# Grouped-query attention: score and value products on strips of 32, or on the whole array among zeros

## What was changed

The keys are set apart as before, and in addition GpSimd makes for each sequence four copies of its queries, in each of which only one strip is kept and the rest is zero (`queries_apart`). A score product then takes all 128 rows of both operands; the zeros drop the other strips. The values of a key-value head stand in a tile of 128 columns of which only its own strip is not zero, so the four value products of a sequence accumulate into one 128-row result instead of each writing its own 32 rows. The values are copied out of PSUM in four instructions a group instead of one. The first hunk repeats definitions that are there already, and removed blank lines are left out.

```diff
@@ -3046,7 +3053,8 @@
         kT = [st.sb(f"kT{b}", [128, TOK]) for b in range(2)]
         swapped = st.sb("halves_swapped", [128, TOK])
         kz = [st.sb(f"keys_apart{b}", [128, WAYS, T]) for b in range(2)]
-        v = [st.sb(f"v{b}", [T, U, KV_HEADS, STRIP]) for b in range(2)]
+        qz = [st.sb(f"queries_apart{b}", [128, KV_HEADS, T]) for b in range(2)]
+        v = [st.sb(f"v{b}", [T, U, KV_HEADS, 128]) for b in range(2)]
         p = [st.sb(f"probs{b}", [T, 8, T]) for b in range(4)]
         pT = st.sb("probsT", [T, 8, T])
         top, total, inv = (st.sb(n, [T, 4, 8]) for n in ("score_max", "prob_sum", "prob_inv"))
@@ -3071,9 +3079,6 @@
         def tokens(u):
             return slice(u * T, (u + 1) * T)
 
-        def lane(r):
-            return slice(STRIP * r, STRIP * r + STRIP)
-
         @block.sync
         def _(sp):
             w.prefetch(sp)
@@ -3089,6 +3094,7 @@
             nc.gpsimd.tensor_tensor(mask16[:, :, :], future.unsqueeze(1).to_broadcast([T, WAYS, T]), core.ones[0:T, 0:T].unsqueeze(1).to_broadcast([T, WAYS, T]),
                                     ALU.mult).then_inc(tables_ready.sem, 1)
             heads = core.constant("head_of_4_in_32").unsqueeze(2).to_broadcast([128, WAYS, T])
+            strips = core.constant("head_of_4").unsqueeze(2).to_broadcast([128, KV_HEADS, T])
 
             def scales(g):
 
@@ -3102,9 +3108,12 @@
 
             def set_apart(M):
                 if M % U == 0:
+                    pool.wait_ge(qT_ready.sem, qT_ready.at(M // U))
                     pool.wait_ge(kT_ready.sem, kT_ready.at(M // U))
                 if M >= 2:
                     pool.wait_ge(scores_made.sem, scores_made.at(0, 2 * (M - 2) + 1))
+                every = qT[M // U % 2][:, tokens(M % U)].unsqueeze(1).to_broadcast([128, KV_HEADS, T])
+                nc.gpsimd.tensor_tensor(qz[M % 2][:, :, :], every, strips, ALU.mult)
                 own = kT[M // U % 2][:, tokens(M % U)].unsqueeze(1).to_broadcast([128, WAYS, T])
                 nc.gpsimd.tensor_tensor(kz[M % 2][:, :, :], own, heads, ALU.mult).then_inc(kz_ready.sem, 1)
 
@@ -3253,17 +3262,14 @@
                 last.then_inc(out_made.sem, 1)
 
             def scores(N):
-                g, n = N // HALVES, N % HALVES
-                u = n // 2
+                n = N % HALVES
                 if N >= 2:
                     pe.wait_ge(shifted.sem, shifted.at(0, N - 2))
                 if n % 2 == 0:
                     pe.wait_ge(kz_ready.sem, kz_ready.at(0, N // 2))
-                if n == 0:
-                    pe.wait_ge(qT_ready.sem, qT_ready.at(g))
                 for b in range(2):
                     r = 2 * (n % 2) + b
-                    nc.tensor.matmul(s_ps[N % 2][0:T, b, 0:4 * T], qT[g % 2][lane(r), tokens(u)], kz[N // 2 % 2][lane(r), :, :].rearrange("p a t -> p (a t)"),
+                    nc.tensor.matmul(s_ps[N % 2][0:T, b, 0:4 * T], qz[N // 2 % 2][:, r, :], kz[N // 2 % 2][:, :, :].rearrange("p a t -> p (a t)"),
                                      start=True, stop=False)
                 for b in range(2):
                     last = nc.tensor.matmul(s_ps[N % 2][0:T, b, 0:4 * T], identity16[:, :], mask16[:, :, :].rearrange("p a t -> p (a t)"), start=False, stop=True)
@@ -3278,7 +3284,7 @@
                     pe.wait_ge(oT_ready.sem, oT_ready.at(0, m // 2 - 1))
                 for b in range(2):
                     r = 2 * (m % 2) + b
-                    last = nc.tensor.matmul(o_ps[lane(r), 0:4 * T], v[g % 2][:, u, r, :], pT[:, 4 * b:4 * b + 4, :].rearrange("p h t -> p (h t)"), start=True, stop=True)
+                    last = nc.tensor.matmul(o_ps[:, 0:4 * T], v[g % 2][:, u, r, :], pT[:, 4 * b:4 * b + 4, :].rearrange("p h t -> p (h t)"), start=(r == 0), stop=(r == KV_HEADS - 1))
                 last.then_inc(attended.sem, 1)
 
             for N in range(SLOTS + LATER + 2):
@@ -3332,7 +3338,10 @@
 
             def copy_values(g):
                 act.wait_ge(v_made.sem, v_made.at(g))
-                nc.scalar.copy(v[g % 2][:, :, :, 0:DH8], out_ps[0:T, 0:U * KV_HEADS * DH8].rearrange("p (u r d) -> p u r d", u=U, r=KV_HEADS)).then_inc(v_ready.sem, 1)
+                src = out_ps[0:T, 0:U * KV_HEADS * DH8].rearrange("p (u r d) -> p u r d", u=U, r=KV_HEADS)
+                for r in range(KV_HEADS):
+                    last = nc.scalar.copy(v[g % 2][:, :, r, STRIP * r:STRIP * r + DH8], src[:, :, r, :])
+                last.then_inc(v_ready.sem, 1)
 
             act.wait_ge(tables_ready.sem, tables_ready.at(0))
             apply(0)
```

More of the change, by code:

```diff
@@ L3011 @@
 STRIP = 32
+KV_HEADS = 4
+WAYS = HEADS8 // KV_HEADS
+STRIP = 32
 def pack_gqa(w):
```

## What the kernel has to compute

```python
N_HEADS, N_KV_HEADS, HEAD_DIM = 16, 4, 8
q = (x @ wq).reshape(B, S, N_HEADS, HEAD_DIM).transpose(0, 2, 1, 3)
k = (x @ wk).reshape(B, S, N_KV_HEADS, HEAD_DIM).transpose(0, 2, 1, 3)
v = (x @ wv).reshape(B, S, N_KV_HEADS, HEAD_DIM).transpose(0, 2, 1, 3)
q = q * cos + _rotate_half(q) * sin
k = k * cos + _rotate_half(k) * sin
k = jnp.repeat(k, N_REP, axis=1); v = jnp.repeat(v, N_REP, axis=1)
scores = jnp.einsum('bhqd,bhkd->bhqk', q, k) / jnp.sqrt(jnp.float32(HEAD_DIM))
scores = jnp.where(causal, scores, -jnp.inf)
attn = jax.nn.softmax(scores, axis=-1)
out = jnp.einsum('bhqk,bhkd->bhqd', attn, v)
return out.transpose(0, 2, 1, 3).reshape(B, S, D) @ wo
...
x = x + _attention(_rmsnorm(x, g1), wq, wk, wv, wo)
```

## Baseline

| | |
|---|---|
| median of 3 runs | 5155.01 us |
| the profiled execution's own time | 5163.53 us |
| its span in the trace | 5161.7 us |
| mean granted TensorE clock over the span | 0.847 of 2.4 GHz |
| TensorE busy over the span | 4133.4 us (80%) |
| VectorE, ScalarE, GpSimd busy over the span | 2878.9, 1730.3, 972.8 us |
| L1_gqa, first to last score product | 2624.9 to 2854.2 us |

### Its profile

One profiled execution on the slowest core, in us unless ns is written; L12 is line 12 of the kernel. 1 busy time (PEld: TensorE's weight loads), 2 busy tenths in 40 slices (PEclk: granted clock), 3 DMA queues, 4 the chain that ended last, 5 costly groups with the idle time before them and its releaser, 6 DMA issues. The chain is left out here.

```text
span 5161.7 us, 73567 instructions
## 1 busy us (share of the span) xinstructions
PE 4133.4 (80%) x24668; PEld 2151.3 (42%) x24668; DVE 2878.9 (56%) x7056; ACT 1730.3 (34%) x2563; POOL 972.8 (19%) x915
## 2 busy tenths in 40 slices
PE   5668699999986669999978877883568799999962
PEld 2234344444444434444434556441234344444431
DVE  5566565656645546666544444336345566665646
ACT  0034244444442215545532210221144244444420
POOL 1236321221200111111022000000035222222100
PEclk8789699999997759999965786885689699999985
DMA  1000000000000110000000000210000000000000
GB/s 38 0 6 1 21 8 7 9 6 6 6 18 5 12 21 11 11 11 11 5 19 1 3 2 0 55 44 5 12 7 1 23 7 9 6 6 9 3 7 6
DMA packets 112827, 56.37 MB, mean 11 GB/s; under 512 B 102686, under 2 KB 108126, under 8 KB 111582
## 3 DMA queue, kind: packets, MB, share of 16 engines
q1 hardware_dynamic: 112606, 53.59, 4.4%
HBM read 51.06 MB, written 1.98 MB: 10 GB/s over the span
## 5 line engine op out<-in xcount | busy, mean ns | idle before, releaser
L1707 DVE TENSOR_REDUCE L_cross_score_max_parts<-L_cross_scores 128x1 f32<-128x512 f32 (+1 forms) x1344 | 814.9, 652 | 527.3 <-PE L_cross_scores L1853 518.8
L1966 ACT ACTIVATE L_cross_expsT<-L_cross_scoresT 128x800 f32<-128x800 f32 x768 | 608.7, 835 | 739.1 <-PE L_cross_scoresT L1868 738.9
L1868 PE MATMUL L_cross_scoresT<-L_cross_q,L_cross_keys 64*128 64x400 f32 x3072 | 619.8, 513 | 22.2 <-DMA L_cross_q<-L_cross_max_by_tile 22.2
L1877 PE MATMUL L_cross_attended<-L_cross_expsT,L_cross_z 128*64 128x400 f32 x3072 | 605.2, 515 | 0.0
L2223 DVE TENSOR_REDUCE L_cross_score_max_parts<-L_cross_scores 128x1 f32<-128x512 f32 (+1 forms) x672 | 409.9, 652 | 215.9 <-PE L_cross_scores L2325 210.0
L1853 PE MATMUL L_cross_scores<-L_cross_keys_half,L_cross_q_half 64*128 64x512 f16 (+1 forms) x1344 | 341.8, 381 | 44.0 <-DVE L_cross_score_max_parts L1707 36.7
L2458 ACT ACTIVATE L_cross_expsT<-L_cross_scoresT 128x800 f32<-128x800 f32 x352 | 275.6, 834 | 287.9 <-PE L_cross_scoresT L2340 287.9
L1868 PEld LDWEIGHTS L_cross_scoresT<-L_cross_q,L_cross_keys 64*128 64x128 f32 x3072 | 286.4, 190 | 163.6 <-issue 50.2
L1877 PEld LDWEIGHTS L_cross_attended<-L_cross_expsT,L_cross_z 128*64 128x64 f32 x3072 | 187.3, 136 | 227.9 <-issue 186.9
L1853 PEld LDWEIGHTS L_cross_scores<-L_cross_keys_half,L_cross_q_half 64*128 64x128 f16 x1344 | 92.0, 94 | 454.8 <-DVE L_cross_score_max_parts L1707 316.8
L2337 PE MATMUL L_cross_scoresT<-L_cross_q,L_cross_keys 32*128 32x400 f32 x1536 | 190.1, 565 | 32.0 <-DMA L_cross_max_row<-L_cross_max_flat 12.2
(11 more groups left out here) (637 smaller groups left out, 7103.0 us busy)
## 6 DMA issues: line engine op xcount, KB each, us to landing
L_cross_ctx<-ctx_rows SPq DMA_DIRECT2D x48, 352.0 KB
L_cross_ctxT<-ctx_cols SPq DMA_DIRECT2D x32, 361.0 KB, 4.1
weights<-L_self_weights_in SPq DMA_DIRECT2D x2, 1218.0 KB, 6.8
weights<-L_experts_weights_in SPq DMA_DIRECT2D x1, 2306.5 KB, 8.7
weights<-L_cross_weights_in SPq DMA_DIRECT2D x2, 1153.0 KB, 5.4
weights<-L_experts_weights_in SPq DMA_DIRECT2D x1, 2199.0 KB, 8.7
weights<-L_rwkv_weights_in SPq DMA_DIRECT2D x1, 1700.5 KB, 14.1
weights<-L_mlp_weights_in SPq DMA_DIRECT2D x2, 643.5 KB, 3.7
```

Source lines behind the costliest of these rows:

```text
L1707: nc.vector.tensor_reduce(top3[:, at, k:k + 1], s_ps[s][:, 0:width], AX.X, ALU.max).then_inc(s_read.sem, 1)
L1868: last = nc.tensor.matmul(t_ps[n % 2][:, s, 0:GROUP], keys[i][on, c * 128:(c + 1) * 128], q[i][on, f * GROUP:(f + 1) * GROUP], start=True, ...
L1877: last = nc.tensor.matmul(o_ps[64 * s:64 * s + 64, 0:GROUP], z[i][:, c, 0, :], p[n % 4][:, s, :], start=(c == 0), stop=(c == STEPS_UNIT - 1))
L1966: nc.scalar.activation(p[n % 4][:, :, :], t_ps[n % 2][:, :, 0:GROUP], ACT.Exp, scale=scale).then_inc(exp_done.sem, 1)
```

## Measured

The kernel needs nearly the same time, 0.41% less.

The kernel with the change took 5131.51 us (median of 7 runs, 5115.64 to 5135.70) beside 5149.32 us for the kernel before (median of 7, 5140.62 to 5156.73). The ratio is 0.9959, 95% interval 0.9943 to 0.9975: about 21 us faster (the medians lie 17.8 us apart), where 60 us were forecast.

What follows compares the result with a forecast made beforehand. TensorE was taken to bound the grouped-query stage: 86 us of score and value products plus 63 us of the rest, with 28 us of gaps, make 177 us, 63 less, taken as 60. Predicted 5,095 us, range 5,065 to 5,170.

Steps and rivals of the forecast that it cites:

- TensorE sets the pace, at the lower level of its clock: Grouped-query stage, 240 us: TensorE busy 211.51 us, every other engine under 126, mean granted clock 0.55, mostly 1.2 GHz.
- On the whole array the clock rises: Score and value products, each using one whole-array operand: clock rises from 0.55 to 1.00, a serial record about 0.335 us.
- The forecast's rival: Same stage: the clock stays, 256 serial records at 0.675 us add 77 us, about 5,232 us; chance one in five.
- The same clock as in L0_self, once strips are gone: L0_self has the same chain with 128-row score products at clock 1.00, 0.377 us a record; the same expected here.
- Strips overlap, the whole array doesn't: Score and value products: two strips run together today, filling 50.4 and 45.7 us; after the change, 128 records each, serial.
- The clock will be 1.00: TensorE in the stage: 256 records at 0.335 us make 86 us, the remaining 115.4 us shrinks to 63; together 149 us.
- The gaps stay as they are: TensorE's gaps in the stage stay at today's 28 us, making 177 us with the 149 us of products.
- GpSimd's extra products are off the path, as it idles over 70%: Stage's GpSimd: 16 more products like that of the keys cost nothing on the path, the engine idling over 70%.
- the lower clock in the stage's first slots: First slots stay at the lower clock and VectorE's 125.6 us come close, so 60 us is taken instead of 63.

## Afterwards

### Why the prediction was right in its direction and wrong in its size

The main cause of the outcome: the change took TensorE's mean granted clock in this stage (from its first score product to the first wide product of the next stage) from 0.56 to 0.88, which cut its busy time by 41.9 us although its products overlap less; and 20.1 us of that came back as idle time, because the other engines did not get faster with TensorE. Its waits grew by 8.6 us for ScalarE's copies of the turned probabilities, by 7.0 us for VectorE's rotation of the next group's queries and keys, and by 4.1 us for GpSimd, which sets the next group's keys apart (copies them among zeros). (A group is four sequences, taken in eight slots of half a sequence each.) The stage went from 252.7 to 230.9 us, the program by about 21 us (ratio 0.9959, 0.9943 to 0.9975).

- "TensorE sets the pace, at the lower level of its clock": right. It was busy 217.2 of 252.7 us there at 0.56. Idle time was not what held the clock down: with the wait for the next group's keys taken out of the kernel before, idle time fell from 35.5 to 29.5 us and the clock went only to 0.58, while after the change it was 0.88 with 55.6 us idle.
- "On the whole array the clock rises": right, and either half does it. With the score products alone on 128 rows the clock was 0.81, with the padded values alone 0.82, with both 0.88. The Trainium skill's page "TensorE: Matmul & The Clock Gate", Part 1, has the clock follow how busy TensorE was. Taken as the engine's busy share this trace contradicts it: 86% busy at 0.56 before, 76% busy at 0.88 after. The forecast's rival, that the clock stays and the time goes up by 77 us, did not come about.
- "The same clock as in L0_self, once strips are gone" was a weaker argument than it looked. That stage has score products of 128 rows, but its value products stand on strips of 32 columns, and its clock was 1.00 in the kernel before all the same:

```profile
365.00:490.00 125.00, 109.48 (x814) 63.46 (x814) 83.44 (x162) 69.24 (x107) 79.93 (x55) 1.00 0.00 1
...
L1079 PE MATMUL L_self_attended<-L_self_probsT,L_self_v 100*32 100x100 f32 x352 | 12.1, 255 | 0.0
```

Strips fill 12.1 of TensorE's 109.5 busy us there, and 97.0 of 217.2 in the stage that was changed. So strips as such do not hold the clock down; how much of them does was not tested.

- "Strips overlap, the whole array doesn't": right in kind. With padded values alone the score strips filled 36.2 us at a clock of 0.82; on the whole array they filled 58.8 us at 0.88. The Trainium skill's page "TensorE: Matmul & The Clock Gate", in its section "Why this matters for your kernels", says that products on different strips run at the same time; the trace agrees.
- "The clock will be 1.00" was the first step that failed. The score and value products had filled 50.4 and 46.6 us; their 256 records at the forecast's 0.335 us, and the rest at 1.00, would have made TensorE's 217.2 us (217.2 - 50.4 - 46.6) x 0.56 + 256 x 0.335 = 153 us. It was busy 175.3, 22 us more. Between groups it stood still for up to 4.7 us, and came back at 1.2 GHz: four score records took 2.96 us instead of 1.50. With products put into the three waits for the keys of a next group, without shortening them, they took 1.59 us, the clock of the stage was 0.93 and the stage 4.5 us shorter; without the added products TensorE was busy 165.9 us, so about 9 of the 22 us hang on these three waits. Others had the same behind them: after two of the three waits for rotated queries (2.88 us each) four score records took 2.50 and 2.88 us. For the lower clock in the stage's first slots the forecast had allowed 3 us. The Trainium skill's page "TensorE: Matmul & The Clock Gate", Part 1 ("HAM oscillation"), has the clock fall back in a gap between bursts of products; the trace agrees.
- "The gaps stay as they are" was the second, of about the same size: idle time went from 35.5 to 55.6 us. In the second group the three intervals between slots from its sixth slot to the next group's first went from 28.5 to 29.5 us together, while its other five went from 35.4 to 27.8. In those three TensorE waits for rotated queries and keys (VectorE) and for operands set apart (GpSimd). That group's two waits for ScalarE's copies, 1.7 and 1.3 us, lie in the other five: there ScalarE works on the next group's input ahead of the copy. All of these are fixed by the order on those engines.
- "GpSimd's extra products are off the path, as it idles over 70%" failed too. They stand in the chain of the first slot of a group: the waits for the operands set apart went from 12.9 to 17.9 us in all. Without them and with the score products in strips, padded values alone gave a stage of 221.3 us and a ratio of 0.9917 (0.9888 to 0.9945), a shorter stage than with the whole change. How much of the difference, nearly 10 us, is GpSimd's chain and how much the overlap of the strips was not separated.

That waits, and the clock that falls in them, stood between 21 and 60 us is shown by moving them: with the next group's operands set apart ahead of a division on GpSimd, the stage took 214.0 us; with the rotation also moved ahead of a sum on VectorE, 196.1 us, at a clock of 0.95 and with 35.4 us idle. The forecast amounted to about 193 (252.7 - 60). This is not to say that the change alone is worth 57 us in such a kernel: the first reordering was worth 13.5 us in the kernel before as well (239.2 us, against 214.0 with the change, so there the change is worth 25 us); both together were not tried on it. The waits for ScalarE's copies were left as they are by both, and no run moved them.

### What to carry to other kernels

When a faster engine is forecast, split the stage by slots and ask of each which engine ends its wait: only slots that this engine paces get shorter, and the others keep their length, with the gained time as idle time. "Idle over 70%" says nothing of an engine that stands in the chain between two bursts of work; look at what is queued ahead of the instruction that the waiter needs. And try each half of a change by itself: here the padded values alone gave a shorter stage (221.3 us) than both halves together (230.9), in one trace of each.

### What the runs showed of the hardware that was not expected

TensorE's granted clock was 0.56 in a stage where it was busy 86% of the time, 97.0 of these 217.2 us with fp32 products on strips of 32 rows or 32 columns, two at a time. It was 0.81 to 0.88 where one or both kinds of product took the whole array, with TensorE busy 73 to 78% of the time. Padding with zeros was enough; the useful work was the same. The runs do not show how the clock depends on the share of such products.
